# Output projection split into three passes and begun within the attention; stacked values in the recurrence

### What is the reference?

```python
# layer 0, on x (16, 100, 512), state = ctx (16, 361, 512)
def step(s, inp):
    k_l, v_l, w_l, r_l = inp
    a = k_l[..., :, None] * v_l[..., None, :]
    out = einsum('bhs,bhst->bht', r_l, faaaa * a + s)     # the "bonus" is the faaaa part
    return a + w_l[..., None] * s, out
y = scan(step, s0, (k, v, w, r))                          # then group norm, gate
x = x + y * g @ Wo.T
xc = ln(x); xk2, xr2 = token_shift_mixes(xc)              # channel mixing
x = x + sigmoid(xr2 @ fWr.T) * (square(relu(xk2 @ fWk.T)) @ fWv.T)
# layer 1: latents = x (16, 100, 512), context (16, 361, 512)
h = concatenate([ctx, latents], 1)
q = latents @ q_w + q_b;  k, v = split(h @ kv_w + kv_b)
attn = softmax(masked(q k^T / DH)) @ v
attn_out = attn @ out_w + out_b + latents
out = rmsnorm(attn_out, postnorm_w)
out = gelu(out @ mlp_w1 + mlp_b1) @ mlp_w2 + mlp_b2 + latents
```

### What does the change do?

In the recurrence the previous token's values are loaded into two 32-row blocks, one above the other; one block becomes the high part and the other the low part, so one matmul over 64 rows replaces two over 32. The bonus is weighed and added on VectorE rather than by GpSimd and TensorE. The keys and values of the context are stored from ScalarE's DMA queue; the last two sequences, rather than one, are projected in channel mixing, and `w_fv` and `w_q` load after the last of these stores. The output bias product moves to channel mixing. The output projection takes three fp32r passes; that of the first group and its norm are spread over the last ten steps of the attention. The squares are summed over the four channel tiles on VectorE before one mean matmul. The hidden buffers of the MLP are three instead of four.

```diff
 # TensorE, recurrence
-                for i in (2 * h, 2 * h + 1):
-                    rows_i = slice(32 * i, 32 * i + 32)
-                    mm(bank[i][:, 0:GT], pick_r[rows_i, q, :], v_hi2[T % 2][rows_i, :], start=True, stop=False)
-                    last = mm(bank[i][:, 0:GT], pick_r[rows_i, q, :], v_lo2[T % 2][rows_i, :], start=False, stop=True)
+                for j in range(2):
+                    rows_j = slice(64 * j, 64 * j + 64)
+                    last = mm(bank[2 * h + j][:, 0:GT], pick_r[rows_j, q, :], v_pair[T % 2][rows_j, h, :], start=True, stop=True)
                 last.then_inc(vals_full.sem, 1)
...
-                if q == 3:
-                    pe.wait_ge(bonus_ready.sem, T + 1)
-                    for i in range(4):
-                        last = mm(bank[4][32 * i:32 * i + 32, 0:GT], ident[:, 32 * i:32 * i + 32], bonus, start=False, stop=True)
...
-                        if U >= QUADS:
+                        if QUADS <= U < ALL_UNITS - QUADS:
                             context(U // QUADS - 1, U % QUADS * HALF + h)
 # ScalarE
+            def high_v(T):
+
+                act.wait_ge(v_in.sem, 16 * 4 * (T + 1))
+                if T > 0:
+                    act.wait_ge(v_lo_set.sem, T)
+                af(v_hi[:, :, 1:GT], v_dup, ACT.Copy, scale=sign).then_inc(v_hi_set.sem, 1)
+                af(v_low[:, :, 1:GT], v_dup, ACT.Copy, scale=is_low).then_inc(v_hi_set.sem, 1)
 # GpSimd
+                tt(v_pair[T % 2], v_low, v_hi.bitcast(F32), ALU.add).then_inc(v_lo_set.sem, 1)
 # VectorE
+                v.tensor_tensor(y_out[:, T % 2, :], bank[4][:, 0:GT], bonus, ALU.add).then_inc(y_ready.sem, 1)
...
+                v.tensor_tensor(bonus, bank[5][:, 0:GT], rec_in[T % CT][:, 1, :], ALU.mult).then_inc(bonus_ready.sem, 1)
 # SyncE, channel mixing
+            sp.dma_start(w_o[2], rows(w_out)).then_inc(weights_in[2].sem, 16)
...
+            sp.wait_ge(ck_stored.sem, 16 * CT * SEQS)
             for n in range(3):
-                store_ctx_values(SEQS - 1, n)
+                sp.wait_ge(cv_stored[n].sem, 16 * SEQS)
+            sp.dma_start(w_off_s[3][2], rows(w_off[3])).then_inc(weights_in[3].sem, 16)
             sp.dma_start(w_off_s[4][2], rows(w_q)).then_inc(weights_in[4].sem, 16)
 # TensorE, first part of channel mixing
-                    ctx_values(SEQS - 1, 0, (0, 1, 2, 3))
+                    for i in (1, 2):
+                        ctx_values(SEQS - 2, i, (0, 1, 2, 3))
...
-                    for i in (1, 2):
+                    for m in range(CT):
+                        ctx_keys(SEQS - 1, m)
+                    for i in range(3):
                         ctx_values(SEQS - 1, i, (0, 1, 2, 3))
 # TensorE, attention and MLP (FIRST_OUT = (54, 55, 58, 59))
+            def out_chunk(ps, g, ct):
+
+                cols = slice(ct * P, (ct + 1) * P)
+                for kt in range(CT):
+                    last = exact(ps[:, 0:GT], (w_o[0][:, kt, cols], w_o[1][:, kt, cols]), (attn_s[0][:, kt, :], attn_s[1][:, kt, :]),
+                                 kt == 0, kt == CT - 1)
+                last.then_inc(oc_full.sem, 1)
+
+            def mean_square(ps, g):
+
+                pe.wait_ge(folded.sem, folded.at(g))
+                mm(ps[:, 0:GT], mean_ones, square_sum, start=True, stop=True).then_inc(ms_full.sem, 1)
+
+            def first_group(M):
+
+                if M in FIRST_OUT:
+                    ct = FIRST_OUT.index(M)
+                    if ct == 0:
+                        pe.wait_ge(wo_lo.sem, wo_lo.at(0))
+                        pe.wait_ge(attn_lo.sem, attn_lo.at(0))
...
+                    out_chunk(bank[7], 0, ct)
+                if M == STEPS - 3:
+                    mean_square(bank[7], 0)
...
-            project_out(0)
-            mean_square(0)
             mlp(0, True, False)
 # ScalarE and VectorE, MLP: the next group's attention is split after block 1
+                    if not last_group and f == 1:
+                        high_attn(g + 1)
...
+                    if not last_group and f == 1:
+                        low_attn(g + 1)
+                    if not last_group and f == 4:
+                        fold(g + 1)
```

More of the change, by code:

```diff
@@ L179, in rwkv_perceiver @@
         eps = sb("eps", [P, 2])
-        one = sb("one", [P, 1])
+        one, sign, is_low = (sb(n, [P, 1]) for n in ("one", "sign", "is_low"))
         std = sb("std", [P, GT])
@@ L227, in rwkv_perceiver @@
         w_off_at = mem.word
-        w_off_s = [mem.split(f"w_{n}", [P, CT, C]) for n in ("o", "fr", "fk", "fv")]
-        w_q_at = mem.word
-        w_off_s.append(mem.split("w_q", [P, CT, C]))
+        w_off_s = [mem.split(f"w_{n}", [P, CT, C]) for n in ("o", "fr", "fk")]
+        w_fv_at = mem.word
+        w_off_s += [mem.split(f"w_{n}", [P, CT, C]) for n in ("fv", "q")]
         mem.at(phase_at)
@@ L241, in rwkv_perceiver @@
         rk, bonus = (sb(n, [P, GT]) for n in ("rk", "bonus"))
+        v_low = sb("v_low", [P, HALF, GT])
+        v_hi = sb("v_hi", [P, HALF, GT], F32R)
+        v_pair = [sb(f"v_pair{p}", [P, HALF, GT], F32R) for p in range(2)]
+        w_ctx = [mem.split(n, [P, CT, C]) for n in ("w_ck", "w_cv")]
+        assert mem.word <= w_off_at
+        mem.at(w_fv_at)
+        ctx_s = [mem.split(f"ctx{p}", [P, CT, CTXE]) for p in range(2)]
+        k_out = [sb(f"k_out{m}", [P, CTXE]) for m in range(CT)]
+        v_out = [sb(f"v_out{n}", [P, C]) for n in range(3)]
+        assert mem.word <= rec_out_end
+        mem.at(rec_out_end)
         f_ones = sb("f_ones", [P, CT, P])
-        v_hi2, v_lo2 = ([sb(f"{n}{p}", [P, GT], F32R) for p in range(2)] for n in ("v_hi2_", "v_lo2_"))
         pick_r = sb("pick_r", [P, 4, P], F32R)
[L246 to L251, removed]
         mem.at(phase_at)
-        w_o = sb("w_o", [P, CT, C])
-        b_at = mem.word
+        mid = tile_ct("mid")
+        hid_at = mem.word
         mask_i = [sb(f"mask_i{p}", [P, CTX], I32) for p in range(2)]
@@ L284, in rwkv_perceiver @@
         o_T = [tile_ct(f"o_T{p}", LEN) for p in range(2)]
-        mem.at(half_1_at)
-        attn, res_in, mid = (tile_ct(n) for n in ("attn", "res_in", "mid"))
-        square_c = attn
+        assert mem.word <= W_O_AT
+        mem.at(W_O_AT)
+        w_o_lo, w_o_hi = (tile_ct(n, C, F32R) for n in ("w_o_lo_", "w_o_hi_"))
+        mid_hi_at = mem.word
+        mem.at(W_O_RAW_AT)
+        w_o_raw = tile_ct("w_o_raw_", C)
+        w_o = (w_o_hi, w_o_lo, w_o_raw)
+        mem.at(half_1_at)
+        attn_s = mem.split("attn", [P, CT, GT])
+        attn_end = mem.word
+        mem.at(attn_end - CT * GT)
+        square_c, square_sum = tile_ct("square_c"), attn_s[2][:, 0, :]
+        assert mem.word == attn_end
+        mid_lo = tile_ct("mid_lo", GT, F32R)
         w_1, w_2 = [None] * W_CHUNKS, [None] * W_CHUNKS
@@ L296, in rwkv_perceiver @@
                     assert mem.word <= h_end
-        res_out = tile_ct("res_out")
[L298 to L302, removed]
+        hid = [sb(f"hid{t}", [P, GT]) for t in range(HID)]
+        assert mem.word <= W_O_AT
+        mem.at(mid_hi_at)
+        mid_hi = tile_ct("mid_hi", GT, F32R)
+        buffers = [sb("hid_r0", [P, GT], F32R)]
+        assert mem.word <= W_O_RAW_AT
+        mem.at(W_O_RAW_AT)
+        res_out = tile_ct("res_out")
+        buffers.append(sb("hid_r1", [P, GT], F32R))
+        mem.at(hid_at)
+        buffers += [sb(f"hid_r{t}", [P, GT], F32R) for t in range(2, 2 * HID)]
         assert mem.word <= half_1_at
-        mem.at(rest_at)
-        hid_hi, hid_lo = ([sb(f"{n}{t}", [P, GT], F32R) for t in range(4)] for n in ("hid_hi", "hid_lo"))
+        hid_hi, hid_lo = buffers[0:HID], buffers[HID:]
         rec_mid = nc.dram_tensor("rec_mid", [4, CT, P, TOK], F32, kind="Internal").ap()
@@ L397, in rwkv_perceiver @@
         kv_w_hi, kv_w_lo = sig("kv_w_hi", 2), sig("kv_w_lo", 2)
-        h_pads_set = sig("h_pads_set", 4)
+        h_pads_set = sig("h_pads_set", 5)
         ctx_full, ctx_kept = sig("ctx_full", CHUNKS), sig("ctx_kept", CHUNKS)
         ck_stored = sig("ck_stored")
-        cv_stored = [sig(f"cv_stored{p}") for p in range(2)]
+        cv_stored = [sig(f"cv_stored{n}") for n in range(3)]
         off_hi, off_lo = (first.later(4, 5) for first in (kvrg_hi, kvrg_lo))
@@ L458, in rwkv_perceiver @@
         o_stored = [sig(f"o_stored{p}") for p in range(2)]
-        mlp_w_hi, mlp_w_lo = (first.later(5, 2 * W_CHUNKS) for first in (off_hi, off_lo))
+        wo_hi, wo_lo = (first.later(5, 1) for first in (off_hi, off_lo))
+        mlp_w_hi, mlp_w_lo = (first.later(6, 2 * W_CHUNKS) for first in (off_hi, off_lo))
+        attn_hi, attn_lo = (first.later(SEQS + GROUPS) for first in (h_hi_set, h_lo_set))
+        oc_full, ms_full = sig("oc_full", CT), sig("ms_full")
+        folded = ff_ready.later(CT * GROUPS, 1)
+        ob_full, ob_set = bonus_full.later(TILES), qb_ready.later(1)
         attn_in = sig("attn_in")
@@ L519, in _, with load_values @@
             sp.wait_ge(v_ready.sem, v_ready.at(GROUPS - 1))
```

(177 more changed lines are left out.)

235 lines of the change are left out of this document (106 added, 129 removed).

### What does the profiler show before the change?

One profiled execution on the slowest core, in us unless ns is written; L12 is line 12 of the kernel. 1 busy time (PEld: TensorE's weight loads), 2 busy tenths in 40 slices (PEclk: granted clock), 3 DMA queues, 4 the chain that ended last, 5 costly groups with the idle time before them and its releaser, 6 DMA issues.

```text
span 1850.0 us, 26815 instructions
## 1 busy us (share of the span) xinstructions
PE 1665.4 (90%) x10608; PEld 1298.8 (70%) x10608; DVE 1040.6 (56%) x1788; ACT 710.4 (38%) x1487; POOL 520.7 (28%) x262
## 2 busy tenths in 40 slices
PE   4799999599999999989898877898998879999998
PEld 2678879366666666567787774666665558888998
DVE  3535624577788788757546534666777734322221
ACT  2343342322222233224324335677877723211211
POOL 0513404577877777700000011010100001111121
PEclk7698897699999999989998888999999979999999
DMA  4021122724334333321211214434334340102010
GB/s 162 18 90 47 69 80 79 253 88 139 110 115 140 111 117 113 98 92 53 90 53 36 97 52 134 111 92 110 96 110 116 133 172 1 72 1 71 0 36 18
DMA packets 115042, 165.27 MB, mean 89 GB/s; under 512 B 25072, under 2 KB 95344, under 8 KB 114928
## 3 DMA queue, kind: packets, MB, share of 16 engines
q1 hardware_dynamic: 113120, 162.07, 27.6%
q10 hardware_dynamic: 1808, 1.62, 0.3%
HBM read 106.78 MB, written 56.89 MB: 88 GB/s over the span
## 4 chain that ended last, share of the span: by engine, by line
PE 69%; DMA 12%; issue 8%; DVE 6%; POOL 3%; ACT 2%; SPq 0%; DVEq 0%; POOLq 0%; ACTq 0%
PE ps_all L728 17%; PE ps_all L729 15%; PE ps_all L730 15%; DMA val_sb<-v_mid 10%; PE ps_all L1126 2%; PE ps_all L828 2%; PE ps_all L816 2%; PE ps_all L1052 2%; PE ps_all L1041 2%; PE ps_all L1067 2%; POOL mixed_raw L1556 1%; PE ps_all L817 1%; DVE ring L1739 1%; DMA res_in<-x_mid 1%; DMA v_mid<-v_out 1%
## 5 line engine op out<-in xcount | busy, mean ns | idle before, releaser
L1607 POOL TENSOR_TENSOR ring<-ring,rec_in 128x1600 f32<-128x1600 f32 x64 | 232.7, 3636 | 105.5 <-DVE ring L1739 105.5
L1739 DVE TENSOR_TENSOR_SCAN ring<-rec_in,ps_all 128x400 f32<-128x400 f32 x256 | 238.7, 974 | 8.5
L1888 DVE CUSTOM_DVE_ANT_0 masked_s<-ps_all,mask_r 100x472 f32<-100x472 f32 x256 | 155.3, 645 | 98.5 <-PE ps_all L1041 98.5
L1457 ACT ACTIVATE probs<-masked_s,row_min 100x472 f32<-100x472 f32 x256 | 174.3, 682 | 75.2 <-DVE row_min L1888 73.9
L1730 DVE TENSOR_TENSOR ps_all<-rec_in,ps_all 128x792 f32<-128x792 f32 x128 | 124.5, 973 | 112.4 <-ACT ps_all L1274 112.4
L1642 POOL TENSOR_TENSOR hid_hi<-hid,one 128x400 fp32r<-128x400 f32 x64 | 54.6, 854 | 355.1 <-ACT hid L1526 355.1
L1956 DVE TENSOR_TENSOR hid_lo<-hid,hid_hi 128x400 fp32r<-128x400 f32 x64 | 36.8, 575 | 200.7 <-POOL hid_hi L1642 200.7
L1526 ACT ACTIVATE hid<-ps_all,vec 128x400 f32<-128x400 f32 x64 | 38.0, 594 | 258.7 <-PE ps_all L730 258.7
L1556 POOL TENSOR_TENSOR mixed_raw<-mixed_raw,ext 128x1600 f32<-128x1600 f32 x16 | 67.7, 4264 | 204.4 <-DVE mixed_raw L1693 204.4
L1052 PE MATMUL ps_all<-heads_sb,probs 100*124 100x100 f32 x1024 | 116.0, 258 | 3.1 <-DVE pT L1893 1.2
L1052 PEld LDWEIGHTS ps_all<-heads_sb,probs 100*124 100x124 f32 x1024 | 101.5, 144 | 15.7 <-issue 5.4
(11 more groups left out here) (286 smaller groups left out, 4214.0 us busy)
## 6 DMA issues: line engine op xcount, KB each, us to landing
rec_mid<-rec_out SPq DMA_DIRECT2D x16, 800.0 KB, 3.6
rec_in<-rec_mid SPq DMA_DIRECT2D x16, 800.0 KB, 4.6
v_mid<-v_out SPq DMA_DIRECT2D x48, 248.0 KB
val_sb<-v_mid SPq DMA_DIRECT2D x16, 744.0 KB
k_mid<-k_out SPq DMA_DIRECT2D x64, 182.0 KB, 3.4
key_sb<-k_mid SPq DMA_DIRECT2D x16, 728.0 KB
ctx_raw<-ctxT SPq DMA_DIRECT2D x16, 722.0 KB, 8.2
w_raw<-w_mlp SPq DMA_DIRECT2D x8, 1024.0 KB, 10.7
```

The costliest lines, as they stand in the source:

```text
L1457: af(probs[M % 2 * 4 + a][0:LEN, 0:KEYS], masked_s[a][0:LEN, :], ACT.Exp, bias=row_min[0:LEN, M % 2, a:a + 1], scale=-1.0, accum_out=row_s ...
L1607: tt(ring[U % RING], ring[U % RING], spread(rec_in[T % CT][:, 2, :], 1, 4), ALU.mult).then_inc(weighed.sem, 1)
L1739: last = v.tensor_tensor_scan(ring[U % RING][:, i, :], w, bank[i][:, 0:GT], 0.0, ALU.mult, ALU.add)
L1888: v.tensor_tensor_reduce(masked_s[a][0:LEN, :], bank[a][0:LEN, 0:KEYS], mask_r[s % 2][0:LEN, :], 1.0, MASKED, ALU.add, ALU.min, accum_out= ...
```

### How long did it take before?

| | us |
|---|---|
| median of 3 runs | 1856.88 (1851.34 to 1861.51) |
| the profiled execution: its time, its span | 1851.87, 1850.0 |
| TensorE busy | 1665.4 (90%) |
| VectorE busy | 1040.6 (56%) |
| ScalarE, GpSimd busy | 710.4, 520.7 |
| chain that ended last: TensorE, DMA, issue, VectorE | 69%, 12%, 8%, 6% |
| plain projection `w_o`, line 1126, 128 matmul records | 46.1 |

### What did the forecast say?

The prediction took VectorE to become the recurrence's limit in place of TensorE. Its terms, -38 recurrence, +24 channel mixing, -26 and +6 attention, -8 later MLP groups, summed to -42 us: 1815 us, range 1785 to 1842.

### Faster or slower?

Run time went up by 1.1%.

The changed kernel takes 1873.30 us (median of 4, 1870.53 to 1876.01) against 1856.91: ratio 1.0106, interval 1.0083 to 1.0129. The profiled execution took 1870.53 us.

What follows compares the result with a forecast made beforehand.

Steps and rivals of the forecast that it cites:

- Recurrence, forecast 38 us less: Recurrence: fewer matmuls make VectorE the limit, a tile falls from 27.2 to 24.7 us over 15 tiles, 38 us less.
- Channel mixing, forecast 24 us more: Channel mixing: moved context sequence (15 us), bias product (6.5 us) and late weights (about 7 us), together counted as 24 us more.
- its 7 us: Channel mixing: two weights load only after the last context store, holding up one's first use by about 7 us.
- End of the attention, forecast 26 less and 6 more: Attention's end: bias product, first projection and norm leave the path, 26 us less; work inside the attention costs 6 more.
- the 6 us: Inside the attention: the matmuls and vector work moved there were to cost 6 us more.
- MLP, forecast 8 less: MLP's later groups: projection and mean square save 14 us, waits for attention tile and its split take about 6 back.
- The way to a slower kernel that was named: Whole kernel: VectorE and hand-offs already pace the recurrence, late weights and ScalarE waits add 20 us: 1873 us; slower 0.07.

### Why was the prediction wrong?

The forecast was 42 us less; the kernel took 16 us more. The main cause: two pieces of work were put at places where TensorE then waits for them.

One is the RMS norm of the MLP's first group, put within the last four steps of the attention. With the norm alone put behind the attention the ratio to the kernel before fell from 1.0106 to 1.0029, 14 us: the four steps took 10.9 us less, the gap ahead of the MLP 8.0 more, and the MLP's first group 9.8 less, since the longer gap lets its loads land in time. The other is the split of the context into high and low parts, put one unit later in each tile of the recurrence. With that alone put back a unit the ratio fell to 1.0044, 11.5 us. With both it fell to 0.9932 (0.9902 to 0.9962), 32 us: the rest of the change makes the kernel faster, though not by 42 us. Term by term:

- **Recurrence, forecast 38 us less, measured 14.** The forecast had VectorE become the limit and a tile fall from 27.2 to 24.7 us; it fell to 26.0. Three sizes were off. First, the price of the removed matmuls: the forecast took 16 at 0.18 us, one after the other, 2.9 us a tile. The trace shows that the 32-row matmuls of a pair had overlapped: four took 0.57 us to the start of the next instruction, the two that replace them 0.39, which is 1.4 us a tile for eight half units. With 0.8 for the bonus matmuls TensorE is relieved of 2.2 us and not 3.7, and 25.1 us a tile is what the kernel does when the split comes earlier. Second, as changed, TensorE waits 0.8 us a tile for the context's low part, so 26.0. Third, 15 tiles at 1.2 us less are 18, but the recurrence starts 4.1 us later (first value matmul at 342.9 instead of 338.8), part of it a longer split of the first values on GpSimd, 1.87 instead of 0.89 us. VectorE did not become the limit: it is busy for 23.9 us a tile and in four tiles idles ahead of 12 of 32 multiplications until TensorE and ScalarE deliver. The Trainium skill says of the array ("TensorE: Matmul & The Clock Gate", Part 3) that matmuls on different groups of 32 rows run concurrently. This trace agrees in part: a pair of 32-row matmuls took 0.28 to 0.29 us, less than twice 0.18, but a pair of 64-row ones, on different groups as well, takes 0.39.

- **Channel mixing, forecast 24 us more, measured 22.** The size was right: 5.45 us are the bias product, 7.1 a wait for the weight `w_fv`, and the rest, 9.5, holds the context sequence that moved there. But the reason given for that wait, a late load, was wrong, and that its 7 us came true is luck: the weight had landed at 851.6 us and its high part was ready at 861.0; the low part stood behind other work in VectorE's order until 874.6. TensorE had been idle since 869.9.

- **End of the attention, forecast 26 less and 6 more, measured 28 less and 27 more.** The gap was sized well; the 6 us were the mis-sized term. They counted the busy time of the projection and the vector work. The four steps that hold the projection are 1.2, 0.6, 1.2 and 3.0 us longer, 6.0 in sum, as counted. What wasn't counted is order. In the last four steps VectorE's sum of the squares (2.9 us), reciprocal (2.7) and scaling (2.3) stand between the minima that the attention waits for, and a table load of 1.28 us on ScalarE delays the root ahead of them: 12.8 us, in which the granted clock was 0.73 instead of 0.87. With the norm behind the attention these steps take 28.4 us instead of 39.3. Nor was it counted that the first group's loads, put ahead of a sequence's own, hold up SyncE's issues and let ScalarE wait 7.0 us and TensorE 4.5: two earlier steps are 8.5 us longer, 20.7 us together. That these loads cause it is read from the trace and wasn't tried by itself; without the norm these two steps still take 20.2 us, and with loads, splits and projection behind the attention too, 9.9.

- **MLP, forecast 8 less, measured 13 more.** The forecast did not count that the gap had hidden transfers. Five of the eight weight loads are issued after the last store of the attention; before, 34.6 us of gap covered them, and after, the MLP starts 3.6 us behind the first issue. The next group's inputs land behind 5 MB of weights, 20 us into the MLP, and TensorE waits 8.6 us for their split; the first group takes 98.5 instead of 88.3 us. With a gap of 14.3 us that wait is 0.7 us and the group takes 88.7. In the later groups the three passes and the single mean matmul do save TensorE time (81.1 us busy in the second group, 83.7 before), but the split of the inputs (1.5 us on ScalarE, 1.8 on VectorE) now lies between the load and the projection: TensorE waits 5.0 us in the second group, where it had waited 1.9, and the groups are 2.8 us longer in sum.

- **The way to a slower kernel that was named** (the recurrence hardly moves because VectorE sets the pace, and late weights and ScalarE's order cost 20 us more: 1873 us) hit the time by luck. The recurrence did move, and VectorE does not set its pace; that ScalarE's order costs time was right, at the end of the attention.

### What carries over to other kernels?

Work moved into a busy loop costs what its engines' orders make of it, not its busy time: look at which instruction of the next step stands behind each moved piece, and leave serial chains (root, reciprocal, scaling) outside. Before closing a gap, list the transfers that it covers and ask where they go when it is gone. Small matmuls on different blocks of partitions may already overlap, so take their price from the start of the next instruction, not from the count.

### What did the runs show of the hardware?

- A square root among exponents took two table loads of 1.28 us on ScalarE within the attention. The Trainium skill has 1283 ns for a load ("ScalarE: Activation LUTs", What ACT_TABLE_LOAD costs); the trace agrees on the load's length.
- Three loads of 744 to 800 KB went out on one queue within 1.3 us, and the queue's next issues were held up: the store behind them took 7.2 us to issue where the same store takes 0.4 us elsewhere in the trace. What it takes to hold up a queue stays open: in the kernel before, two of these loads went out without the third, and the three weight loads of 1 MB behind them took 1.9 us to issue together.
